# Spare TensorE products in its known waits, key loads reordered, and the recurrence's decay handled by halves

## What was changed

`keep_warm(bank, n)` issues n bf16 products of ones, 128 x 128 by 128 x 512, into a PSUM bank that is not in use; nothing reads them. They are put at the start (22 and 4), before the first attention's softmax (8), before the slots' rows come back (34), after their transposes (3), around the fourth block's transposes (5 and 2), and at five ticks of the last attention's plan (2 each). The decay of tiles 0 and 1 is handled by halves of four sequences: sigmoid, clamp and scan of the first half go ahead of the second half's XT, and a one-column Sigmoid is placed ahead. On the SP queue the rows of ones go first and the keys of sequences 2 and 3 behind the queries; on GpSimd the key loads of b + 2 go in front of the parts of the maxima of b, and one query split with two bias additions moves from behind b = 1 to behind b = 2.

```diff
--- before.py
+++ after.py
@@ -333,6 +333,8 @@
         q4_mm = sem("q4_mm")
         q4_first = sem("q4_first")
         uu_used = sem("uu_used")
+        aiv_half = sem("aiv_half")
+        sig_half = sem("sig_half")
         q4_out = sem("q4_out")
         q4_split = sem("q4_split")
         q4_split1 = sem("q4_split1")
@@ -412,8 +414,12 @@
         ORDER = ("q_mm", "x_tr", "x_out", "q_out", "x_add", "zero_bank", "ln_stats", "ln_norm", "parts", "sums_tr",
                  "normalise", "out_tr", "out_mm", "maxima", "scores", "weighted", "os_evac", "add", "mix_last")
 
+        FILL = (21, 23, 25, 27, 28)
+
         def run_block4(**own):
             for tick in range(PLAN_END):
+                if tick in FILL and "fill" in own:
+                    own["fill"]()
                 for name in ORDER:
                     for n, at, x in PLAN:
                         b = (tick - at) // TICKS
@@ -588,13 +594,13 @@
             key_ones(sp, 0)
             load_keys(sp, 0)
             sp.wait_ge(state, RT)
-            key_ones(sp, 2)
-            load_keys(sp, 2)
+            for s in (2, 3):
+                key_ones(sp, s)
             query_ones(0, 1)
             queries_through(0)
-            key_ones(sp, 3)
+            load_keys(sp, 2)
+            queries_through(1)
             load_keys(sp, 3)
-            queries_through(1)
             for b in range(B):
 
                 sp.wait_ge(np_out, b + 1)
@@ -633,8 +639,8 @@
                                   base=DK - 1 - DK * 24, pattern=[[DK, MW]], channel_multiplier=-1))
             gp.iota(negn[:], pattern=[[-1, B]], base=0, channel_multiplier=0,
                     allow_small_or_imprecise_dtypes=True).then_inc(consts, 1)
-            def rsqrt(L):
-                for g in range(G):
+            def rsqrt(L, *groups):
+                for g in groups or range(G):
                     pool.wait_ge(var_ready, G * ln(L) + g + 1)
                     gp.tensor_tensor(rstd[:, GB * g:GB * g + GB], ve[:, GB * g:GB * g + GB], mhalf[:],
                                      ALU.pow).then_inc(rstd_ready, 1)
@@ -736,7 +742,7 @@
                     XN[:, b, :], None, slots_out,
                     bass.IndirectOffsetOnAxis(ap=tb(12).bitcast(U32)[:, b:b + 1], axis=0)
                 ).then_inc(gat[b], 16)
-            rsqrt(3)
+            rsqrt(3, 0)
 
             pool.wait_ge(side_mm, len(SIDE))
             for i in (2, 3):
@@ -747,6 +753,7 @@
                 link(gp.memset(t, 0.0))
             gp.memset(BT[0][:, :, 0:1], 1.0 / FLOOR)
             gp.memset(BT[1][:, :, 0:1], 1.0 / FLOOR).then_inc(pads, 1)
+            rsqrt(3, 1)
             bias(3)
 
             def rsqrt_pair(p):
@@ -775,6 +782,10 @@
             for b in range(B):
 
                 i = b % 2
+                if b >= 2 and b + 2 < B:
+
+                    pool.wait_ge(st_mm, HG * NJ * (b - 1))
+                    load_keys(pool, b + 2)
                 pool.wait_ge(mx_out, PAIRS * (b + 1))
                 if b >= 2:
                     pool.wait_ge(np_tr, b - 1)
@@ -787,14 +798,10 @@
                     bias_pair(0)
                     bias_pair(1)
                     rsqrt_pair(3)
-                elif b == 1:
+                if b == 2:
                     split_query(3)
                     bias_pair(2)
                     bias_pair(3)
-                if b >= 2 and b + 2 < B:
-
-                    pool.wait_ge(st_mm, HG * NJ * (b - 1))
-                    load_keys(pool, b + 2)
             rsqrt(5)
 
 
@@ -916,20 +923,24 @@
                                         bias=CB[:, c:c + 1])
                 ins.then_inc(h_out, 1)
             side("gather")
-            xt_out(xn_tr, 3 * G, xt_ready)
+            sc.activation(BQ16[:, 0:1], BQ16[:, 0:1], ACT.Sigmoid)
+            xt_out(xn_tr, 3 * G, xt_ready, [0])
             act.wait_ge(pads, 1)
 
-            def gate(j, w):
+            def gate(j, w, groups=range(G)):
                 dst = (DEC, UU)[w]
-                act.wait_ge(aiv_mm, AT[j, w] + 1)
-                for g in range(G):
+                if groups == [0]:
+                    act.wait_ge(aiv_half, AT[j, w] + 1)
+                else:
+                    act.wait_ge(aiv_mm, AT[j, w] + 1)
+                for g in groups:
                     src = PS[2 * aiv_pair(j, w) + g][:, 0:GC].rearrange("p (b t) -> p b t", b=GB)
                     o = dst[:, j, GB * g:GB * g + GB, 1:TP]
                     if w == 0:
                         ins = sc.activation(o, src, ACT.Sigmoid, bias=CB[:, C_DEC + j:C_DEC + j + 1])
                     else:
                         ins = sc.activation(o, src, ACT.Sigmoid)
-                ins.then_inc(sig, 1)
+                ins.then_inc(sig_half if groups == [0] else sig, 1)
 
             def square(j):
                 act.wait_ge(clamped, j + 1)
@@ -941,9 +952,13 @@
                 act.wait_ge(squares, j + 1)
                 sc.activation(SQ[j % 4], SQ[j % 4], ACT.Sqrt, scale=-1.0, bias=onesf[:, 0:1]).then_inc(roots, 1)
 
-            gate(0, 0)
+            for j in range(2):
+                gate(j, 0, [0])
+            xt_out(xn_tr, 3 * G, xt_ready, [1])
+            for j in range(2):
+                gate(j, 0, [1])
             for j in range(RT):
-                if j + 1 < RT:
+                if 1 < j + 1 < RT:
                     gate(j + 1, 0)
                 gate(j, 1)
                 if j == 0:
@@ -1098,9 +1113,16 @@
                                          start=(k == 0), stop=(k == KT - 1))
                     ins.then_inc(side_mm, 1)
 
+            def keep_warm(bank, n):
+
+                for _ in range(n):
+                    mm(bank[:], onesb[:], onesb[:].unsqueeze(1).broadcast_to([P, 4, P]), start=True, stop=True)
+
             pe.wait_ge(consts, 1)
+            keep_warm(PS[4], 22)
             transposes(0, 0)
             transposes(0, 1)
+            keep_warm(PS[4], 4)
 
             pe.wait_ge(ld["w0"], 64)
             for i in range(12):
@@ -1162,6 +1184,9 @@
                         ins = add_logits(g, keys, r[:, g * GC:g * GC + keys * T])
             ins.then_inc(logits_mm, 1)
             side("soft")
+            pe.wait_ge(base_out, 1)
+            pe.wait_ge(ramps, B)
+            keep_warm(PS[2], 8)
 
             def project0(b):
 
@@ -1261,14 +1286,16 @@
             mm(PS[5][0:T, 0:B * E], onesb[0:T, 0:T], oh[:, B * E:2 * B * E], start=False, stop=True
                ).then_inc(pos_mm, 1)
             side("route")
+            keep_warm(PS[0], 34)
             for g in range(G):
                 pe.wait_ge(xs_ld[g], 16)
                 transposes(None, g, xs_tr)
+            pe.wait_ge(xg_ready, B)
+            pe.wait_ge(side_out, SIDE_AT["route"])
+            keep_warm(PS[6], 3)
             pe.wait_ge(xst_ready, KT * G)
             pe.wait_ge(ld["w1"], 16)
             pe.wait_ge(ld["w2"], 16)
-            pe.wait_ge(xg_ready, B)
-            pe.wait_ge(side_out, SIDE_AT["route"])
             for i in range(E + 1):
                 if i < E:
                     e = i
@@ -1300,12 +1327,16 @@
                              start=(k == 0), stop=(k == KT - 1))
                 return ins
 
+            keep_warm(PS[2], 5)
             transposes(3 * B, 0)
             pe.wait_ge(side_out, len(SIDE))
+            keep_warm(PS[4], 2)
             pe.wait_ge(ld["wa"], 16)
             pe.wait_ge(xt_ready, 3 * KT * G + KT)
-            for i in range(3):
-                aiv(i, 0)
+            for n in range(3):
+                ins = aiv(n, 0)
+                if n < 2:
+                    ins.then_inc(aiv_half, 1)
             transposes(3 * B, 1)
             pe.wait_ge(xt_ready, 4 * KT * G)
             for i in range(3 * RT):
@@ -1475,7 +1506,8 @@
                 project(4 * B + b, lambda k: OT[b % 2][:, k], lambda k: W4[:, 3, k, :], Y4)
 
             run_block4(maxima=maxima, parts=parts_tr, scores=scores, weighted=weighted,
-                       sums_tr=sums_tr, out_tr=out_tr, out_mm=out_mm, mix_last=mix_last, x_tr=x_tr, q_mm=q_mm)
+                       sums_tr=sums_tr, out_tr=out_tr, out_mm=out_mm, mix_last=mix_last, x_tr=x_tr, q_mm=q_mm,
+                       fill=lambda: keep_warm(PS[4], 2))
 
             pe.wait_ge(wf_ready, 1)
             for b in range(B):
@@ -1703,18 +1735,33 @@
                 v.tensor_tensor_scan(flat(UU[:, j]), flat(DEC[:, j]), flat(UU[:, j]), 0.0, ALU.mult, ALU.add
                                      ).then_inc(state, 1)
 
+            def reset_scan(j, g):
+                b0, n = (0, B) if g is None else (GB * g, GB)
+                a = DEC[:, j, b0:b0 + n]
+                bt = BT[j % 2][:, b0:b0 + n]
+                ins = v.tensor_scalar(a[:, :, 1:TP], a[:, :, 1:TP], FLOOR, 1.0, ALU.max, ALU.min)
+                if g == 0:
+                    link(ins)
+                else:
+                    ins.then_inc(clamped, 1)
+                    dve.wait_ge(clamped, j + 1)
+
```

(27 more changed lines are left out.)

## The computation

```python
# six blocks in a row
x = x + L0_attn(ln(x))          # 16 heads of 16, attention over the 8 sequences' axis, with position ramps
x = x + L0_xattn(ln(x), ctx)    # one head of 256 over 361 context rows
x = x + L0_ffn(ln(x))           # router, 8 experts of 100 slots: relu(x W1) W2, scattered and gathered
x = x + L1_attn(ln(x))          # the recurrence below
x = x + L1_xattn(ln(x), ctx)    # 16 heads of 16 over 361 context rows, exact maxima, softmax
x = x + ln(x) @ ternary(W).T

def L1_attn(x):                 # D_REC = 1024, chunks of 64 steps
    a, i, v = split(x @ W_aiv, 3)
    a = sigmoid(a + decay_bias); i = sigmoid(i)
    u = sqrt(maximum(1 - a * a, 1e-8)) * (i * v)
    h = chunked_scan(a, u)      # h[t] = a[t] * h[t-1] + u[t], with floors of 1e-10 by chunk
    return h @ W_mix + b_mix
```

## Where the time went without the edit

| | |
|---|---|
| median time | 470.53 us |
| the three runs | 470.37, 470.53, 471.48 us |
| profiled execution | 474.21 us, its span 472.5 us |
| TensorE (PE) busy | 416.3 us, 88% |
| VectorE (DVE) busy | 261.8 us, 55% |
| ScalarE (ACT) busy | 170.9 us, 36% |
| GpSimd (POOL) busy | 134.4 us, 28% |
| chain that ended last | PE 56%, DVE 19%, DMA 6%, issue 6%, ACT 6%, POOL 5% |
| mean granted TensorE clock | 0.917 |

### One profiled run, no edit

The page is one execution under the profiler, slowest core; times in us unless marked ns, Lnnn a source line. Parts: engine busy times, 40 slices in busy tenths (PEclk is TensorE's granted clock), DMA queues, the critical chain, the costliest instruction groups (busy, mean ns, idle before and its releaser), DMA issues.

```text
span 472.5 us, 7422 instructions
## 1 busy us (share of the span) xinstructions
PE 416.3 (88%) x2936; PEld 278.0 (59%) x2936; DVE 261.8 (55%) x483; ACT 170.9 (36%) x349; POOL 134.4 (28%) x185
## 2 busy tenths in 40 slices
PE   1999976967999998299799999989989998999976
PEld 1556643635467775297655555567657665666654
DVE  4048567798023652011726999963883575775232
ACT  0450530001543124122319467602053663666720
POOL 4720049232763006701560000000350733221000
PEclk9999999996999988579979999999985997999968
DMA  8992003000111796422200000097621273130002
GB/s 237 380 252 83 1 1 95 0 0 1 48 47 48 246 376 261 120 61 67 61 1 0 2 0 0 4 214 170 154 63 28 67 190 88 46 81 4 4 0 69
DMA packets 32829, 42.17 MB, mean 89 GB/s; under 512 B 7692, under 2 KB 29112, under 8 KB 32398
## 3 DMA queue, kind: packets, MB, share of 16 engines
q1 hardware_dynamic: 29877, 34.18, 24.4%
q0 software_dynamic: 2304, 5.76, 4.5%
q10 hardware_dynamic: 614, 1.77, 1.7%
HBM read 33.00 MB, written 8.98 MB: 89 GB/s over the span
## 4 chain that ended last, share of the span: by engine, by line
PE 56%; DVE 19%; DMA 6%; issue 6%; ACT 6%; POOL 5%; SPq 1%; ACTq 0%; DVEq 0%; POOLq 0%
PE banks L1057 6%; PE banks L1448 5%; PE banks L1112 4%; PE banks L1433 4%; PE banks L1402 4%; PE banks L1097 4%; PE banks L1086 3%; DVE RA L481 2%; PE banks L1046 2%; PE banks L1327 2%; PE banks L1137 2%; DVE NM L1797 2%; PE banks L1218 2%; DMA RC<-NT 2%; PE banks L1279 2%
## 5 line engine op out<-in xcount | busy, mean ns | idle before, releaser
L1797 DVE TENSOR_REDUCE NM<-banks 100x2 f32<-100x722 f32 x64 | 56.7, 904 | 29.9 <-PE banks L1402 29.6
L1299 PE MATMUL banks<-XT,RBG 128*128 128x400 f32 x192 | 67.6, 515 | 2.1 <-ACT XT L811 2.1
L1299 PEld LDWEIGHTS banks<-XT,RBG 128*128 128x128 f32 x192 | 37.6, 197 | 31.3 <-issue 3.9
L1005 ACT ACTIVATE CT<-banks 128x400 f32<-128x400 f32 (+1 forms) x72 | 35.8, 503 | 32.5 <-PE banks L1433 31.0
L811 ACT ACTIVATE XT<-banks 128x800 f32<-128x800 f32 x12 | 10.0, 838 | 82.3 <-PE banks L1046 82.3
L1327 PE MATMUL banks<-W,RC 128*100 128x256 f32 x128 | 30.7, 379 | 1.2 <-DVE RC L1703 1.2
L1046 PE MATMUL banks<-identf,XN 100*128 100x100 f32 x96 | 15.1, 319 | 18.5 <-DVE XN L1515 10.0
L754 POOL TENSOR_TENSOR rstd<-ve,mhalf 100x2 f32<-100x2 f32 x4 | 2.8, 700 | 89.9 <-DVE ve L1765 89.9
L1448 PE MATMUL banks<-CT,RV 128*17 128x100 f32 (+1 forms) x576 | 26.5, 277 | 0.0
L1185 PE MATMUL banks<-RC,SELT 128*128 128x400 f32 x64 | 23.8, 519 | 2.7 <-DVE RC L1598 2.4
L1086 PE MATMUL banks<-CT,W 128*128 128x361 f32 x64 | 24.4, 534 | 1.9 <-ACT SELT L833 1.9
(11 more groups left out here) (241 smaller groups left out, 857.4 us busy)
## 6 DMA issues: line engine op xcount, KB each, us to landing
RA<-in_L_ffn_W SPq DMA_DIRECT2D x2, 2048.0 KB, 11.6
k_parts<-RA SPq DMA_DIRECT2D x18, 180.5 KB, 3.2
RBG<-in_L_attn_W_aiv SPq DMA_DIRECT2D x1, 3072.0 KB
CT<-in_ctx_t SPq DMA_DIRECT2D x2, 1444.0 KB, 11.3
RA<-k_parts SPq DMA_DIRECT2D x12, 180.5 KB, 5.9
RBG<-k_parts POOLq DMA_DIRECT2D x12, 180.5 KB, 4.0
RA<-k_parts POOLq DMA_DIRECT2D x12, 180.5 KB, 3.7
RBG<-in_ctx SPq DMA_DIRECT2D x2, 1024.0 KB, 17.6
```

The costliest lines, as they stand in the source:

```text
L1005: sc.activation(P4[slot][0:n, g * HG * T:(g + 1) * HG * T], PS[4 + w % 2][0:n, 0:HG * T], ACT.Exp).then_inc(st_exp, 1)
L1299: ins = mm(PS[2 * aiv_pair(j, w) + g][:, 0:GC], WA[:, k, c:c + P], XT[:, k, GC * g:GC * g + GC], start=(k == 0), stop=(k == KT - 1))
L1797: v.tensor_reduce(NM[:, b % 2, 2 * i:2 * i + 2], PP[w % 2][0:T, :, 0:S], AX.X, ALU.max, negate=True).then_inc(mx_out, 1)
```

## Forecast, written ahead of the run

The prediction took TensorE to bound most of the kernel, at half speed after each long wait. Its terms summed to -15.5 us, of which -14 was taken in case a fill fails, giving 456.5 us, range 450 to 463.

## Timing with the edit

Change in run time: -3.5%.

| | before | after |
|---|---|---|
| median | 471.51 us (10 runs) | 453.53 us (10 runs) |
| lowest to highest | 465.55 to 476.65 | 451.24 to 459.21 |
| ratio, with its 95% interval | | 0.9646 (0.9593 to 0.970) |
| profiled span | 472.5 us | 456.5 us |
| mean granted clock in that profile | 0.917 | 0.955 |

The change makes the kernel faster by 3.5%. A median takes every run and a ratio only those within 1.5% of the fastest run of their kernel, so the two can differ a little, and the profiled run of either kernel is one of its slower ones. Stages are therefore compared between profiles, and whole times between medians or by the ratio.

The account below looks back on a forecast made before the run.

Parts of the forecast that it names:

- terms that rest on the spare products: Start -3.5, slots and experts -3.5, fourth block -1.5 (with the halves and earlier table load), last attention's half-clock stretch -5 us.
- two terms for the queues: Queries no longer stored behind 1 MB of keys, and parts of the maxima no longer behind GpSimd's bias additions: -1 us each.
- parts of the maxima no longer behind the bias additions on GpSimd: -1: Last attention: the maxima's parts no longer wait behind GpSimd's bias additions, claimed to save 1 us.
- If the ten products at the ticks hold the clock: -5: Around 350 to 366 us, 16 us at half clock: ten spare products at the ticks hold the clock, saving 5 us.
- other limits stand behind TensorE: Same half-clock stretch: VectorE's maxima and the DMA of the maxima's parts become the limit before all 8 us return.
- Start, "-3.5": Kernel start: 19.2 us shrink to about 16.3 and the first transposes give 0.7, so -3.5 us.
- Slots and experts, "-3.5": Behind the slots' wait: two transpose groups save some 0.7 each, one counts; 8 us at 0.66 become 5.3; -3.5 us.
- Fourth block, "-1.5": Recurrence start: 6.86 us shrink to 4.1, products ahead cost about 1.3; with the halves and earlier table load -1.5 us.
- Queries not stored behind the keys, "-1": Query stores of the last attention no longer stand behind 1 MB of keys, claimed to save 1 us.

## Review

### Why the prediction was right, and why mostly for another reason than it gave

The forecast was 456.5 us within 450 to 463, from a sum of 15.5 us of which 14 were taken; the kernel went from 471.51 to 453.53 us. The direction and the size were right. The sum was made mostly of TensorE's clock: 13.5 of the 15.5 us stood in terms that rest on the spare products, the halves only helping in one of them. Those products gave 5.7 us in the median when put in alone and cost 3.3 us when taken out. The total was met because two terms for the queues, put at 1 us each, were far too small, and that is luck.

**Main cause.** The gain comes mainly from the reordering of the queues, the larger part of it, as far as can be told, from that of GpSimd's instruction stream. With all 88 spare products taken out of the kernel after and the rest kept, it took 456.83 us, still 3.2% less than before; with the 88 products alone put into the kernel before, 465.71 us, 1.2% less. With GpSimd's stream alone reordered in the kernel before, it took 462.95 us against 470.74: 7.8 us or 1.7% by the medians, 2.3% by the ratio (0.977, 0.9661 to 0.9879); with the SP queue alone reordered, 466.28 us, 1.0% less (0.9831 to 0.9964). In the profiles the stretch from the fourth query product to the sixth sequence fell from 84.5 to 76.7 us, and it is 76.7 us as well with GpSimd's reordering alone. The single effects carry intervals of about a per cent that overlap one another: undone in the kernel after, GpSimd's order cost 3.2 us in the median, which its interval does not set clear of nothing.

**The step that failed: "parts of the maxima no longer behind the bias additions on GpSimd: -1".** The mechanism was named; its size was 4.6 to 7.8 us. In the kernel before this order alone took 7.8 us off the median and off the stretch behind the fourth query product; undone in the kernel after, it put 4.6 us back on that stretch. The prediction gives no working for its 1 us. It left out that behind the bias additions (2.45 us) the parts' own small DMAs were issued together with 1.1 MB of key loads: the chain of before shows landings of 4.18 and 5.74 us, and where the old order was kept the median landing of these 3.1 KB transfers was 2.8 to 4.0 us in four profiles, against 1.7 to 2.1 us in the four with the new order. It also left out that waits of this length let the clock fall once more (0.50 from 396 to 402 us in the kernel before), which did not happen behind the fourth query product in any profile with the new order, apart from the end of a fall that had begun ahead of it. With the old order it happened in three of four. The rows for this could be had before the change: the landing of 5.74 us was one of the three longest DMA pieces of that chain. That the key loads slow the small DMAs by sharing the DMA engines is the likeliest reading (their mean share was 0.99 from 376 to 380 us); it was tried only through the order, not by itself. Nor did any run move the key loads without the bias additions, or the other way round, so how the gain is split between the two is open. The Trainium skill, page "DMA: Bandwidth & Descriptors", section "Queues, rings and completion order", says that a DMA's semaphore increment lands only after every earlier write from the same DMA engine, across its queues; that would make a small transfer wait for a large one of another queue, and the landings here agree with it, without showing it.

**"If the ten products at the ticks hold the clock: -5".** The stretch from the first to the fourth query product gained 4.7 us in the profiles, so the number came true, but mostly not by this cause. With no spare product at all the stretch was 41.6 us, and with only the SP queue reordered in the kernel before 41.1 us, against 44.9 before and 40.2 after: 3.3 to 3.8 of the 4.7 us come without the ten products. Without them alone the kernel took 453.89 us, the same. Put into the kernel before they did not hold the clock, which stood at 0.50 from 348 to 360 us. The clock held through this stretch in two profiles, both with the ten products and the reordered SP queue; in the six others it fell, for 3 to 17 us. And when it fell for 17 us, from 340 to 357 us in the kernel without the ten products, the way to the sixth sequence was only 5.0 us longer: the prediction's caution that other limits stand behind TensorE was right.

**Start, "-3.5".** This is the one term with the wrong sign in the profile of after: +1.9 us. The 22 products bring TensorE to full speed before the first transposes (their interval falls from 0.43 to 0.21 us at about 7 us), but the last normalisation on VectorE came 2.5 us late, TensorE stood idle for 2.46 us of it, the clock fell to 0.50 until about 21 us and the first projections ran at half speed after all, behind four more spare products (1.91 us):

```profile
11.91 1.03 POOL L658 TENSOR_TENSOR PEM<-M,CF 128x504 f32<-128x504 f32 x1
...
12.88 1.80 POOL L662 MEMSET SELT<- 128x2048 f32 x1
...
14.89 0.60 PE L1061 MATMUL banks<-identf,XN 100*128 100x100 f32 x2 [2.46 <-DVE XN L1547]
15.11 0.32 PEld L1119 LDWEIGHTS banks<-onesb 128*128 128x128 bf16 x2
15.28 1.91 PE L1119 MATMUL banks<-onesb 128*128 128x512 bf16 x4
```

In the three other profiles with these products the projections end at 29.4 to 31.3 us, against 32.6 to 33.2 without them, so they usually win 1.3 to 3.8 us there. But the stretch behind, up to the router, is then 137.6 to 137.8 us in place of 135.2 to 136.6, so that more than half of it is gone by the router. The eight products ahead of the first softmax did not prevent the low clock that comes there, and with them it lasted longer: the clock stands at 0.50 for about 7 us in all four profiles with the spare products (82 to 89 us in the kernel after) and for 3 to 4 us in the four without (81 to 84.5 us before). Why is not shown. The way from the first to the last output product of that attention takes 30.2 to 30.3 us in the four profiles with them, in place of 29.4 to 29.7 in three without and 28.0 in the fourth, so it is a part of the longer stretch and not all of it.

**Slots and experts, "-3.5".** Right: 49.0 to 45.5 us, and 44.6 to 45.5 in all four profiles with the spare products against 47.1 to 49.0 without. **Fourth block, "-1.5".** Too small: 1.8 us from the spare products, though five of them stand in the way of the transposes (the run with only the SP queue reordered shows 1.2 us without any, so not all of it need be theirs), and 1.4 us more in the recurrence from the halves (72.4 with them, 73.8 without, in every profile). The latter frees VectorE: TensorE then works 60.72 us on end, where before the chain went through scans. **Queries not stored behind the keys, "-1".** Too small. The effect that it names is there, 0.8 us from the first to the second query product, but this order alone brought 466.28 us in place of 470.74, 4.5 us by the medians with an interval of 0.4 to 1.7%. The first query store was read back after 3.5 us in place of 5.5, the stretch to the fourth query product fell by 3.8 us and the one behind it by 2.7 us in its profile (of a run of 462.39 us, below that median).

**What stays open.** Both orders, the products and the halves together give 3.5%; the first three alone give 2.3, 1.0 and 1.2% (by the medians 1.7, 0.9 and 1.2), and the halves never ran alone. Within these intervals the whole times can't tell whether the parts overlap. The profiles say that the two orders do: from the first query product to the sixth sequence they take off 9.7 and 6.5 us alone, and 11.1 us where both are in without spare products. The tail is 20.1 to 20.2 us in three profiles and 22.9 to 24.4 in five, as the clock stands at 0.50 in it or not, with no relation to the change; it may be a part of the spread of every kernel here.

### What to carry to other kernels

A load of later data that an engine issues should stand ahead of its work for the small, urgent transfer and not right behind it, and additions without urgency should stand behind that work: here the two together were worth 1.7 to 2.3% alone, and all spare products together 1.2%, with intervals that overlap. A store that the next step waits for should not be issued behind a megabyte of loads (1.0% alone). Where TensorE's clock is low, ask what would limit the stretch at full clock before the half is booked as gain; 17 us at half clock cost 5.0 us in a profile and nothing in the medians. Spare products pay in a long wait with a known end (8 us for the slots, 3.5 us back in the profiles), and little where the work in the wait is already dense or the wait's end moves.

### What the runs showed of the hardware

VectorE can stand still for the whole of GpSimd's instructions. The last normalisation at the start, 0.41 to 0.55 us in its other instances, took 2.93 us while GpSimd's product and memset of 1.03 and 1.80 us ran, in one of eight profiles. The clamp of the first half in the recurrence, placed there by the change, meets GpSimd's bias addition in all four profiles that have the halves. It takes 4.33 to 4.43 us in three of them and 3.41 us in the fourth, where it began later, in place of 0.37, and ends about 0.2 us behind the addition each time:

```profile
239.01 4.53 POOL L673 TENSOR_TENSOR X<-X,RB 100x2048 f32<-100x2048 f32 x1 [1.50 <-DVE XN L1547]
239.43 4.33 DVE L1742 TENSOR_SCALAR RA<-RA 128x400 f32<-128x400 f32 x1 [0.50 <-ACT RA L940]
```

The Trainium skill, page "SBUF — State Buffer", section "Who interferes with whom", says that the two engines share one pair of ports under an exclusive lock for the whole instruction; the second case agrees, and in the first VectorE waited through two instructions of GpSimd, not one.

The granted clock can stay at 0.50 although TensorE is busy all the time: 12.00 of 12.00 us from 348 to 360 us in the run with the spare products alone, and 8.00 of 8.00 us from 358 to 366 us in the kernel before. At the start of the recurrence of the kernel before, the f32 records ran at 0.67 us each from 236.3 us and at 0.34 us from about 241.7 us. And the clock column reads 1.00 at the very start, while the first spare products stand 0.43 us apart; there only the records' spacing tells the speed.
